# A graph layer's edge counts from rows of four edges for twelve destinations, with the slab loads moved to ScalarE's queue

### Which function is being tuned?

```python
N_NODES, D = 1250, 1024          # 41,250 edges, sorted by destination, self loops among them

def sage(h, src, dst, Ws, Wn, b):
    h_neigh = segment_sum(h[src], dst, num_segments=N_NODES)
    return h @ Ws + h_neigh @ Wn + b

h = relu(layernorm(x))           # (1250, 1024), f32
h = sage(h, src, dst, Ws1, Wn1, b1)
h = sage(h, src, dst, Ws2, Wn2, b2)
out = x + h
```

### What does the change do?

A window has 12 destinations in place of 16, and a DRAM row 4 edges in place of 5; one row in six is sampled. There are 106 windows (before 80), each counted by four matmuls of 120 columns (before five of 160). Fetches and rebasing go by ten windows (before eight), the ring of one-hots has five places (before four), a PSUM group four windows (before three). The edges lie on 123 partitions, the last of them padded by a memset of VectorE. SP issues all row fetches one after another; the slabs of Wn1's second half and the first tile of Ws1 are issued by ScalarE, in its own order of work.

```diff
-WIN = 16
-NW = NPAD // WIN
-WPT = P // WIN
-ROW = 5
+WIN = 12
+NW = 2 * -(-N // (2 * WIN))
+FETCH = 10
+NFETCH = -(-NW // FETCH)
+ROW = 4
 ROWX = 16
-EROWS = E // ROW
-SAMPLE = 3
-EP = 125
-EPP = E // EP
-RPP = EPP // ROW
+SAMPLE = 6
+EP = 123
+RPP = 84
+EPP = RPP * ROW
+TAIL = E - (EP - 1) * EPP
+EROWS = EP * RPP
+NOWHERE = 2047
 NSAMP = RPP // SAMPLE
 KEY = WIN + 2
-ANY = 8
+ANY = 10
 NCOL = NT * WIN
-GROUP = 3
+GROUP = 4
 NG = -(-NW // GROUP)
-HOT = 4
+HOT = 5
 NS = NW // 2
-SPW = WPT // 2
+SPF = FETCH // 2
 SLAB_LAG = 8
...
-def sync_order():
-
-    ends = y1_ends()
-    yield ("windows", EARLY - 1)
-    for p, event in enumerate(stage1_order()):
-        if event[:2] == ("y1", NT - 1):
-            yield ("slab", event[2])
-            if event[2] == 2:
-                yield ("windows", EARLY)
-        if event == ("y1", 2 * NT - 1, 6):
-            yield ("w_st", 0)
-        if p in ends and ends[p] == NT - 1:
-            yield ("windows", EARLY + 1)
 
 
...
+        if p in slabs:
+            yield ("load", slabs.index(p))
+        if event == ("y1", 2 * NT - 1, 6):
+            yield ("w_st", 0)
...
             for k in range(KF):
-                load_w(wn1, 0, k)
+                load_w(k)
             for t in range(2, 4):
                 load_x_tile(t)
-            sp.dma_start(edge_ints[:, 0, :], src.rearrange("(p e) -> p e", p=EP)).then_inc(edges_in, 16)
-            sp.dma_start(edge_ints[:, 1, :], dst.rearrange("(p e) -> p e", p=EP)).then_inc(edges_in, 16)
+            sp.wait_ge(edges_padded, 1)
+            for part, ends in enumerate((src, dst)):
+                sp.dma_start(edge_ints[0:EP - 1, part, :],
+                             ends[0:(EP - 1) * EPP].rearrange("(p e) -> p e", p=EP - 1)).then_inc(edges_in, 16)
+                sp.dma_start(edge_ints[EP - 1:EP, part, 0:TAIL],
+                             ends[(EP - 1) * EPP:E].rearrange("(p e) -> p e", p=1)).then_inc(edges_in, 16)
...
-                    row_i[0:1, a * WPT:(a + 1) * WPT], engines=(mybir.EngineType.SP,), min_val=0, max_val=EROWS,
-                    skip_runtime_bounds_check_because="a count of sampled edges times 3, less 3 and at least 0: at most EROWS - 3")
-                for j in range(WPT):
-                    sp.dma_start(window_edges[:, a * WPT + j, :],
-                                 edge_rows[bass.ds(rows[j], P), :]).then_inc(windows_in[a], 16)
+                    row_i[0:1, fetched(a)[0]:fetched(a)[-1] + 1], engines=(mybir.EngineType.SP,), min_val=0, max_val=EROWS,
+                    skip_runtime_bounds_check_because="a count of sampled edges times 6, less 6 and at least 0: at most EROWS - 6")
+                for w, row in zip(fetched(a), rows):
+                    sp.dma_start(window_edges[:, w, :], edge_rows[bass.ds(row, P), :]).then_inc(windows_in[a], 16)
 
             sp.wait_ge(rows_saved, 32)
             sp.wait_ge(row_found, 1)
-            for a in range(EARLY - 1):
+            for a in range(NFETCH):
                 load_windows(a)
-
-            def load_w_st():
-                sp.dma_start(W_st_raw[:, LO, :, :], ws1[:, 0:P].rearrange("(k p) c -> p k c", p=P)).then_inc(wst_in, 16)
-
-            for what, n in sync_order():
-                if what == "slab":
-                    slab_used(n)
-                    load_w(wn1, 1, n)
-                elif what == "w_st":
-                    sp.wait_ge(w_used, KF - 1 + 2)
-                    load_w_st()
-                else:
-                    load_windows(n)
...
-            for a in range(NT):
-                pool.wait_ge(windows_in[a], WPT * 16)
-                rows = window_edges[:, a * WPT:(a + 1) * WPT, :]
+            for a in range(NFETCH):
+                pool.wait_ge(windows_in[a], len(fetched(a)) * 16)
+                these = slice(fetched(a)[0], fetched(a)[-1] + 1)
+                rows = window_edges[:, these, :]
                 place = rows[:, :, 2 * ROW:3 * ROW]
 
                 def in_pairs(field):
                     return rows[:, :, field * ROW:(field + 1) * ROW].rearrange("p (u e) i -> p u e i", e=2)
 
                 def pairs(tile):
-                    return tile[:, a * SPW:(a + 1) * SPW, :, :].rearrange("p u i e -> p u e i")
+                    return tile[:, these.start // 2:these.stop // 2, :, :].rearrange("p u i e -> p u e i")
 
                 nc.gpsimd.tensor_copy(pairs(pair_m), in_pairs(0))
-                nc.gpsimd.tensor_tensor(place, place, win_start[:, a * WPT:(a + 1) * WPT].unsqueeze(2).to_broadcast([P, WPT, ROW]),
+                nc.gpsimd.tensor_tensor(place, place, win_start[:, these].unsqueeze(2).to_broadcast([P, len(fetched(a)), ROW]),
                                         ALU.subtract).then_inc(clipped, 1)
                 pool.wait_ge(clipped, 2 * a + 1)
                 nc.gpsimd.tensor_scalar(place, place, -1.0, float(WIN), ALU.max, ALU.min).then_inc(clipped, 1)
...
+            def load_w(k):
+
+                if k == KF - 1:
+                    act.wait_ge(y1_done, NT)
+                else:
+                    act.wait_ge(w_used, k + 1)
+                act.dma_start(W_raw[:, k, LO, :], wn1[k * P:(k + 1) * P, HALF:D]).then_inc(w_raw[k], 16)
+
             def load_w_st(j):
-                act.wait_ge(wst_used, j)
+                if j:
+                    act.wait_ge(wst_used, j)
+                else:
+                    act.wait_ge(w_used, KF - 1 + 2)
                 act.dma_start(W_st_raw[:, LO, :, :],
                               ws1[:, j * P:(j + 1) * P].rearrange("(k p) c -> p k c", p=P)).then_inc(wst_in, 16)
 
...
+                elif what == "load":
+                    load_w(n)
+                elif what == "w_st":
+                    load_w_st(0)
...
-                dve.wait_ge(edges_in, 32)
+                dve.wait_ge(edges_in, 64)
...
-                dve.wait_ge(edges_cast, 1)
+                dve.wait_ge(edges_cast, 3)
...
+            nc.vector.memset(edge_ints[96:EP, :, TAIL:EPP], NOWHERE).then_inc(edges_padded, 1)
...
-                dve.wait_ge(rebased, u // SPW + 1)
+                dve.wait_ge(rebased, u // SPF + 1)
                 dve.wait_ge(hot_free, 2 * u + 2)
                 nc.vector.tensor_tensor(hot_m[:, u % HOT, :, :, :], iota_m[:, :, :].unsqueeze(1).to_broadcast([P, ROW, P, 2]),
                                         pair_m[:, u, :, :].unsqueeze(2).to_broadcast([P, ROW, P, 2]), ALU.is_equal)
```

### What did one profiled run look like?

The page is one execution under the profiler, slowest core; times in us unless marked ns, Lnnn a source line. Parts: engine busy times, 40 slices in busy tenths (PEclk is TensorE's granted clock), DMA queues, the critical chain, the costliest instruction groups (busy, mean ns, idle before and its releaser), DMA issues.

```text
span 652.7 us, 8550 instructions
## 1 busy us (share of the span) xinstructions
PE 640.9 (98%) x3304; PEld 556.8 (85%) x3304; DVE 325.8 (50%) x432; ACT 151.6 (23%) x252; POOL 218.3 (33%) x198
## 2 busy tenths in 40 slices
PE   7999989999999999999999999999999999999997
PEld 5788768887899999999999988888888888887885
DVE  6763898871232643544412473325377987611111
ACT  5444243222111102111203122221334333100000
POOL 6224362000374976578740258003224012000000
PEclk9999999999999999999999999999999999999999
DMA  8622331003277467666763676544322242011111
GB/s 300 212 46 50 85 98 49 33 34 116 69 235 250 174 219 271 201 220 208 264 231 98 228 261 213 161 147 148 125 81 81 81 148 95 32 65 49 62 48 64
DMA packets 62725, 90.63 MB, mean 139 GB/s; under 512 B 16545, under 2 KB 34987, under 8 KB 62678
## 3 DMA queue, kind: packets, MB, share of 16 engines
q1 hardware_dynamic: 42342, 76.08, 35.2%
q10 hardware_dynamic: 20336, 13.91, 6.8%
HBM read 58.49 MB, written 31.48 MB: 138 GB/s over the span
## 4 chain that ended last, share of the span: by engine, by line
PE 94%; DVE 2%; DMA 1%; SPq 1%; ACT 1%; issue 1%; POOL 0%; ACTq 0%; DVEq 0%; POOLq 0%
PE PS L1274 29%; PE PS L1237 17%; PE PS L1109 15%; PE PS L1290 14%; PE PS L1245 14%; PE PS L1101 4%; DMA W_raw<-wn_in 1%; PE PS L1135 1%; DVE W L900 1%; SPq L445 0%; DVE HT L883 0%; DVE W L896 0%; ACT hbuf L709 0%; ACT y_out L674 0%; ACT HT L700 0%
## 5 line engine op out<-in xcount | busy, mean ns | idle before, releaser
L1274 PE MATMUL PS<-right,left 128*128 128x512 f32 x840 | 190.6, 389 | 0.0
L1274 PEld LDWEIGHTS PS<-right,left 128*128 128x128 f32 x840 | 157.7, 188 | 32.7
L1109 PE MATMUL PS<-W,HT 128*128 128x512 f32 (+1 forms) x456 | 114.8, 399 | 2.9 <-ACT y_out L674 1.9
L1237 PE MATMUL PS<-HT,W_st 128*128 128x416 f32 (+1 forms) x576 | 110.6, 352 | 1.0 <-issue 1.0
L1237 PEld LDWEIGHTS PS<-HT,W_st 128*128 128x128 f32 x576 | 108.3, 188 | 2.3 <-issue 1.5
L1109 PEld LDWEIGHTS PS<-W,HT 128*128 128x128 f32 (+1 forms) x456 | 81.3, 185 | 21.5 <-ACT y_out L674 3.0
L657 POOL TENSOR_TENSOR left_sum<-h1T 128x640 f32<-128x640 f32 x24 | 43.5, 1813 | 155.7 <-PE PS L1274 118.4
L624 POOL TENSOR_TENSOR prep_sum<-quarters 128x512 f32<-128x512 f32 x40 | 60.1, 1505 | 106.0 <-PE PS L1109 63.7
L1245 PE MATMUL PS<-AT,y_st 128*128 128x416 f32 (+2 forms) x480 | 92.3, 352 | 0.0
L1245 PEld LDWEIGHTS PS<-AT,y_st 128*128 128x128 f32 (+1 forms) x480 | 90.3, 188 | 0.8
L1290 PE MATMUL PS<-y_high,AT 128*128 128x512 f32 (+1 forms) x200 | 78.3, 392 | 0.0
(11 more groups left out here) (96 smaller groups left out, 461.3 us busy)
## 6 DMA issues: line engine op xcount, KB each, us to landing
sums_dram<-prep SPq DMA_DIRECT2D x40, 512.0 KB, 3.5
right<-sums_dram SPq DMA_DIRECT2D x40, 512.0 KB, 3.4
y_dram<-y_out ACTq DMA_DIRECT2D x18, 256.0 KB, 2.0
y_st_raw<-y_dram ACTq DMA_DIRECT2D x8, 576.0 KB
s<-x_in SPq DMA_DIRECT2D x18, 256.0 KB
out<-s SPq DMA_DIRECT2D x18, 256.0 KB
xin<-x_in SPq DMA_DIRECT2D x8, 512.0 KB, 11.7
W_raw<-wn_in SPq DMA_DIRECT2D x16, 256.0 KB, 5.3
```

The lines of the kernel that those rows point to most:

```text
L1109: ins = nc.tensor.matmul(PS[:r, bank, :], HT[:, a, k, t * P:t * P + r], W[:, k, b, :], start=first and m == 0, stop=last and m == 2)
L1237: ins = nc.tensor.matmul(PS[:, banks[c], 0:w_], W_st[:, a, k, :], HT[:, b, k, o_:o_ + w_], start=k == 0 and m == 0, stop=False)
L1274: ins = nc.tensor.matmul(PS[:, BANKS2[g % 8], :], left[:, k, a, i * P:(i + 1) * P], right[:, KB - 1 - k, b, :], start=k == 0 and j == 0, s ...
```

### How long did it take before?

| what | before |
|---|---|
| median of 3 runs | 652.96 us (652.35 to 654.62) |
| the profiled execution's own time | 654.48 us |
| its span | 652.7 us |
| PE busy | 640.9 us, 98%, 3304 matmuls |
| DVE busy | 325.8 us, 50% |
| ACT busy | 151.6 us, 23% |
| POOL busy | 218.3 us, 33% |
| 80 to 90 us | PE 8.05 us busy, DVE 10.00, ACT 5.72 |
| 110 to 120 us | PE 10.00 us busy, DVE 7.41, ACT 3.16 |
| weight load of a count matmul (128 f16 columns) | 97 ns, beside 188 ns for 128 f32 columns |
| granted TensorE clock | 1.00 throughout |

### Faster or slower?

Run time went down by 0.8%.

| | before | changed |
|---|---|---|
| median of 8 runs each | 652.8 us (651.32 to 654.64) | 648.4 us (645.31 to 650.53) |
| ratio | | 0.992 (95% interval 0.9892 to 0.9949) |
| the profiled execution's own time | 654.48 us | 650.44 us |
| its span | 652.7 us | 648.6 us |
| PE busy | 640.9 us | 636.8 us |

What follows compares the result with a forecast made beforehand. TensorE was taken to bound the kernel from 69 to 155 us, where the change acts. Savings of 4.1 (counts), 1.4 (stall) and 0.2 us (sampling) sum to 5.7 us off 652.96: 647.3 us, range 645.3 to 650.0.

Steps and rivals of the forecast that it cites:

- the cheaper count stream: Count matmuls on TensorE: 400 at 72.7 ns (29.1 us) become 424 at 59 ns (25.0 us), saving 4.1 us, 5.2 at best.
- the allowance for the weight load: Count matmuls: 59 ns taken instead of 56.3 ns, in case loading 128 weight columns shows behind 120 moving columns.
- The slope between 80 and 160 columns: Count matmuls: 40 ns at 80 columns and 72.7 ns at 160 give 0.41 ns a column, 56.3 ns at 120.
- The stall at the slab loads: TensorE's 1.86 us stall behind SP's eight row fetches: mostly gone once ScalarE issues the slabs, saving 1.4 us.
- the fetches would run ahead of the counts: SP's row fetches: all 106 still run well ahead of the counts; no cost put on them.
- The sampling matmuls: Sampling on TensorE, 22 matmuls of 80 columns taking 0.88 us before: the change saves about 0.2 us.
- The one-hots: VectorE's one-hots in the count stage: 70.8 us for 53 pairs against 72.3 us, staying behind TensorE, though closer.
- The way to the slower side: Count stage: matmuls stay at 72.7 ns (1.7 us more), VectorE adds 2 us, stall stays; about 656.5 us, slower 0.05.

### Why was the prediction right in its total and missed a term?

The prediction was 647.3 us (645.3 to 650.0), faster by 5.7 us; the medians are 652.8 and 648.4 us, 4.4 us faster. The direction and the range held. Three sizes were off, and one cost was missing.

**The main cause of the gain is the cheaper count stream.** A window of 12 destinations takes four count matmuls of 120 columns where one of 16 took five of 160. The saving was put at 4.1 us, with 59 ns a matmul for fear that the weight load would show behind 120 moving columns, and at 5.2 us at best. It runs at 55.3 ns: 400 x 72.7 ns was 29.1 us, 424 x 55.3 ns is 23.4 us, 5.6 us less. Two kernels with the new and the old windows (and their layouts of the edges), both with the slabs on ScalarE and edge loads over 112 partitions and a rest, took 645.97 us (4 runs) and 651.56 us (10 runs). That is 5.6 us by the medians and 3.9 us by their ratios to the kernel before (0.9898 and 0.9957), so the match with 5.6 us to the tenth can be chance. In their traces the stage of the counts, from the first count matmul to the last 36 slab products, is 4.8 us shorter (80.6 against 85.4 us), as a group of nine slab products behind the shorter counts takes some 0.02 us more each time (most 2.13 in place of 2.11 us on the chains). The step that failed here is the size of this term: the allowance for the weight load was wrong. The slope between 80 and 160 columns (56.3 ns for 120) came within 1 ns, but in part by luck: its lower point, the sampling matmuls, load one column of weights and not 128, and in the changed kernel 14 of these at 106 columns take 0.77 us, 55 ns each, as much as a count matmul of 120.

**The stall at the slab loads was the second term,** put at 1.4 us of the 1.86 us, since ScalarE's issue time and the short way from load to use were to leave some. In the traces nothing was left: with the slab loads moved to ScalarE alone, TensorE was busy for all 10.00 us of 80 to 90 us, where it had 8.05 us, and with that move and the old windows the stage of the counts took 85.4 us in place of 87.9 us, 2.5 us less. The mechanism was right (eight row fetches on SP, 3.97 us, ahead of the slabs delay ScalarE by 3.04 us, and through it a PSUM bank and TensorE by 1.86 us), the size too small for these traces. The timed runs are less sure: the move alone gave 651.39 us beside 653.28 us, 1.9 us less with an interval that just takes in no change, and among executions with a mean clock of 0.999 or more both medians are 651.4 us; with the edges loaded over 112 and 13 partitions as well it was 651.56 us beside 654.27 us, and beside 653.3 us at that clock.

**The two parts are not independent, though the sum added them as if they were.** With the new windows and the slabs put back on SP, behind 80 of the 106 fetches, the kernel took 669.87 us: in the changed kernel the first 90 of the 106 fetches take SP 61.94 us (38.16 to 100.10 us) and the last starts at 112.2 us, the slabs are due from about 73 us on (73.31 us in the kernel before), and TensorE stood for 17.22 us. That the fetches would run ahead of the counts was right. That they would still be running when the slabs are due, so that the new windows in this order need the move, was not seen.

**The missing cost is the edge load.** The edges now lie on 122 partitions and a padded one; the prediction doesn't mention their loads, and so put them at nothing. In the profiled execution VectorE waited 3.98 us for the edges, TensorE stood for 2.86 us, and then ran at half its clock (granted 0.50 from 28.6 to 32.0 us), so that the first count came at 72.50 us in place of 69.12 us, which gave back 3.4 us of the 7.2 us that the stage of the counts gained. The loads over 122 partitions are the cause, not the one-row loads beside them: with those moved to ScalarE's queue, VectorE's wait stayed at 3.48 us; with the 122 rows loaded as 112 and 10, it was gone, the DMA share at 14 to 15 us was 1.08 in place of 0.26, the clock stayed 1.00, and the first count started at 68.37 us. The loads over 122 partitions kept few of the sixteen DMA engines busy. Their packets ran at most three at a time in the changed kernel and 2.05 on average; in the kernel before, with 125 partitions, up to eight and 4.2 on average; with 124 and 1, 3.6; with 112 and 10, up to sixteen and 7.5. VectorE's wait falls as more run at a time: 3.40 to 3.98 us in the three kernels with 122 partitions in one load, at most 0.8 us with 125, 1.11 us with 124 and 1, none with 112 and 10. Why a load over 122 rows gets so few stands in no trace here.

**The sampling matmuls** were to save 0.2 us; they take 0.77 us in place of 0.88 us, 0.1 us less. **The one-hots** were to take 70.8 us of VectorE and took 71.1 us; TensorE waited 0.2 us for them.

**The way to the slower side** (72.7 ns a matmul, a VectorE that binds, a stall that stays) failed in its first condition: the pace is 55.3 ns. Its terms add up to 656.7 us (1.7 and 2 us on 652.96), where about 656.5 us was said.

So the total was near partly by luck. In the traces the stage of the counts gained 7.2 us where its two terms had 5.5 us, and the profiled execution gave 3.4 us back at a place that was not looked at.

How much of this the median pays isn't settled. The four executions of the changed kernel with a mean clock of 0.997 took 648.4 to 650.5 us, and the profiled one is of these; the four at 1.00 have a median of 645.6 us. With the edges loaded over 112 and 10 partitions all four executions had 1.00, but their median, 646.0 us, is no lower than that. So the repair is shown to take away the wait, and it may make the lower clock rarer; a gain beyond that isn't shown. Nor is the lower clock the edge load's doing alone: the kernel before has it in 12 of 25 executions (median 654.5 us beside 651.4 us for the others), and with its slabs issued by ScalarE in one of 20 (two kernels, ten executions each). That suggests that the stall at the slabs can cost clock too, but no trace shows it. Even with the clock at 0.999 or 1.00 the times spread by 4 to 5 us (643.4 to 648.2 us with the repair, 650.3 to 654.5 us before), and no run here explains that.

### What carries over to other kernels?

When a layout changes its number of partitions, price its loads anew and look at the chain ahead of the stage that is meant to gain: 122 rows in one load held the first count up by some 3.4 us in the profiled execution, and 112 and 10 rows in two loads removed the wait. In a stream of short matmuls, price a new width from widths that the trace has, at best of matmuls with the same weight load; an allowance on top needs a row that shows it. Compare executions at the same mean granted clock before you credit a cause with a microsecond or two. And before many small fetches go into a queue, lay their total time against the moment at which the next important load of that queue is due.

### What was not expected of the hardware?

- A count matmul of 120 f16 columns with its own load of 128 weight columns repeats every 55.3 ns, though the weight load is wider than the moving data. At 160 columns it is 72.7 ns.
- A load over 122 partitions does its harm to the queue as well: SP's issue of a load behind it took 2.53 and 3.50 us, where the same loads behind 112 and 10 partitions took 0.22 and 0.25 us, and the DMA share fell to 0.26 with six tiles of x waiting to be issued.
- TensorE's gap of 2.86 us was followed by 3.4 us at a granted clock of 0.50, from 28.6 to 32.0 us, which took about another 1.6 us: eight transposes took 1.71 us on the chain in place of 0.87 us. The three traced kernels with 122 partitions in one load all show it there (gaps of 2.3 to 2.9 us, 0.57 on average over 28 to 32 us in each); the other five, with gaps of 0.4 us at most at these products, show 1.00.
- SP's row fetches at an address from a register take 0.69 us each (61.94 us for the first 90), more than their own 0.33 us of issue: most start 0.52 us after the one before, in both kernels, and some wait for longer, up to 3.04 us in the changed kernel. In the kernel before the first 64 take 0.63 us each (40.31 us).
